# Scores of the memory layer by head pairs, over rotated keys laid out as diagonal blocks

### Which function is being tuned?

```python
def step(carry, inp):                      # over 32 segments of 32 tokens
    mem, z = carry
    q_s, k_s, v_s, qn_s, kn_s = inp        # q_s, k_s rotated; qn_s, kn_s not
    scores = jnp.einsum('bhnd,bhmd->bhnm', q_s, k_s) * SCALE
    scores = jnp.where(mask, scores, -jnp.inf)
    sdpa = jnp.einsum('bhnm,bhmd->bhnd', jax.nn.softmax(scores, axis=-1), v_s)
    sq = elu1(qn_s)
    num = jnp.einsum('bhnk,bhkv->bhnv', sq, mem)
    den = jnp.einsum('bhnk,bhk->bhn', sq, z)[..., None]
    mem_out = num / (den + 1e-06)
    out = beta * mem_out + (1.0 - beta) * sdpa
    sk = elu1(kn_s)
    prev_v = jnp.einsum('bhnk,bhkv->bhnv', sk, mem) / jnp.einsum('bhnk,bhk->bhn', sk, z)[..., None]
    mem = mem + jnp.einsum('bhnk,bhnv->bhkv', sk, v_s - prev_v)
    z = z + sk.sum(axis=2)
    return ((mem, z), out)
...
x = x + memory_layer(layernorm(x))         # layer 7 of 8; 4 x 1024 tokens, 16 heads of 64
x = x + _L1_ffn_ref(...)
```

### What was edited?

A new tile `keys_by` holds, for two slots, the rotated keys of each head pair as diagonal blocks: head 0 on partitions 0 to 63 of its columns, head 1 on partitions 64 to 127 of its own, zeros elsewhere. GpSimd clears it once, and two transfers per slot place the keys in it, issued between the `mates` of the next slot and the transfers of `mem_by`. `score` contracts over 128 rows and gives both heads of a pair at once, in one PSUM bank, and comes behind `prev` and `num` in TensorE's order. The wait for the evacuation of the slot before (`m1_ready`) goes from `score` to `prev`, and VectorE waits for `scored` where it waited for `recalled`.

```diff
--- before.py
+++ after.py
@@ -1891,6 +1891,7 @@
         t1, t2, mates = s.sb("t1", [P, 4 * P]), s.sb("t2", [P, 2, 4 * P]), s.sb("mates", [P, 2, 4 * P])
         rope_qk = s.sb("rope_qk", [P, 2, 2 * PB, P])
         el = s.sb("el", [P, 3, 2 * PB, P])
+        keys_by = s.sb("keys_by", [P, 2, 2, PB, P])
         mem = s.sb("mem", [P, NQ, BATCH, PB, E1])
         mem_by = s.sb("mem_by", [P, NQ, 2, BATCH, PB, E1])
         lift = s.sb("lift", [P, NQ, 2, QH * D])
@@ -1912,11 +1913,12 @@
         b_out = ps[:, UP + 2:UP + 4, OT:OT + 2 * P].rearrange("p c (d f) -> p c d f", f=P)
 
         names = ("rows_loaded", "gate_loaded", "loaded", "made", "g_ready", "setup", "xn_ready", "turned", "xt_ready", "proj_ready", "t2_ready", "mates_even", "mates_odd",
-                 "ab_used", "below_ready", "er_ready", "below_exp", "el_ready", "rope_ready", "lift_ready", "lifted", "scored", "recalled", "s1_ready", "rd_ready", "nm_ready",
+                 "ab_used", "below_ready", "er_ready", "below_exp", "el_ready", "rope_ready", "keys_even", "keys_odd", "lift_ready", "lifted", "scored", "recalled", "s1_ready", "rd_ready", "nm_ready",
                  "known", "u_ready", "den_ready", "dn_ready", "m1_ready", "p_ready", "share_ready", "own_gated", "rsum_ready", "pn_ready", "pt_ready", "pte_ready",
                  "upd_ready", "mem_ready", "placed_a", "placed_b", "placed_c", "placed_d", "weighed", "ot_copied", "out_ready", "x_ready", "stats")
         S = {n: s.sem(n) for n in names}
         mates_ready = (S["mates_even"], S["mates_odd"])
+        keys_placed = (S["keys_even"], S["keys_odd"])
         placed = (S["placed_a"], S["placed_b"], S["placed_c"], S["placed_d"])
 
 
@@ -1934,7 +1936,8 @@
             return ap.rearrange("p (k e) d -> p e k d", e=2)
 
         prev_view, num_view = (ps[:, bank, 0:QH * E1].rearrange("p (h d) -> p h d", d=E1) for bank in range(2))
-        score_view = both_banks(SC, PB * SEG)
+        score_of = ps[:, 0, SC:SC + 2 * PB * SEG].rearrange("p (e k t) -> p e k t", e=2, k=PB)
+        score_view = ps[:, 0, SC:SC + 2 * PB * SEG].rearrange("p (e x) -> p e x", e=2)
 
         def values_of(j):
             return lift[:, j % NQ, 0].rearrange("p (h d) -> p h d", h=QH)
@@ -1970,6 +1973,14 @@
                 sp.dma_start(cs[:], rope).then_inc(S["loaded"], 16)
                 sp.dma_start(wv_s[:], wv).then_inc(S["loaded"], 16)
                 sp.dma_start(wo[:], w_out.rearrange("(n f) d -> f n d", f=P)).then_inc(S["loaded"], 16)
+                def place_keys(k):
+                    sp.wait_ge(S["rope_ready"], k + 1)
+                    if k >= 2:
+                        sp.wait_ge(S["scored"], k - 1)
+                    for e in range(2):
+                        half = slice(D * e, D * e + D)
+                        sp.dma_start(keys_by[half, k % 2, e], rope_qk[half, k % 2, PB:2 * PB]).then_inc(keys_placed[k % 2], 16)
+
                 for k in range(N):
 
                     sp.wait_ge(S["t2_ready"], k + 1)
@@ -1977,12 +1988,15 @@
                         sp.wait_ge(S["rope_ready"], k - 1)
                     for odd in range(2):
                         sp.dma_start(mates[1 - odd:P:2, k % 2, :], t2[odd:P:2, k % 2, :]).then_inc(mates_ready[k % 2], 16)
+                    if k:
+                        place_keys(k - 1)
                     if 0 <= k - 4 < N - NQ:
                         j = k - 4
                         sp.wait_ge(S["mem_ready"], j + 1)
                         for e in range(2):
                             half = slice(D * e, D * e + D)
                             sp.dma_start(mem_by[half, j % NQ, e], mem[half, j % NQ]).then_inc(placed[j % NQ], 16)
+                place_keys(N - 1)
 
             @block.gpsimd
             def _(pool):
@@ -2008,7 +2022,8 @@
                 for e in range(2):
                     nc.gpsimd.memset(mem_by[D * e:D * e + D, :, e, :, :, D:E1], 1.0e-6).then_inc(S["made"], 1)
                 pool.wait_ge(S["made"], 16)
-
+                nc.gpsimd.memset(keys_by[:], 0.0).then_inc(S["made"], 1)
+                pool.wait_ge(S["made"], 17)
 
                 pool.wait_ge(S["share_ready"], 1)
                 for q in range(NQ):
@@ -2038,6 +2053,7 @@
                 def rotate(k):
                     if k >= 2:
                         pool.wait_ge(S["scored"], k - 1)
+                        pool.wait_ge(keys_placed[k % 2], 32 * (k // 2))
                     pool.wait_ge(S["ab_used"], k + 1)
                     pool.wait_ge(mates_ready[k % 2], 32 * (k // 2 + 1))
                     nc.gpsimd.tensor_tensor(rope_qk[:, k % 2].rearrange("p a b -> p (a b)"), t1[:], mates[:, k % 2, :], ALU.subtract).then_inc(S["rope_ready"], 1)
@@ -2131,11 +2147,9 @@
 
                 def score(j):
                     r = j % 2
-                    pe.wait_ge(S["rope_ready"], j + 1)
-                    if j:
-                        pe.wait_ge(S["m1_ready"], j)
-                    for_heads(lambda half, bank, blk, b, tok: nc.tensor.matmul(ps[tok, bank, SC + blk * SEG:SC + blk * SEG + SEG], rope_qk[half, r, blk, tok], rope_qk[half, r, PB + blk, tok],
-                                                                               start=True, stop=True, skip_group_check=True)).then_inc(S["scored"], 1)
+                    pe.wait_ge(keys_placed[r], 32 * (j // 2 + 1))
+                    for_pairs(lambda blk, b, tok: nc.tensor.matmul(score_of[tok, :, blk, :], rope_qk[:, r, blk, tok], keys_by[:, r, :, blk, tok],
+                                                                   start=True, stop=True, skip_group_check=True)).then_inc(S["scored"], 1)
 
                 def weigh(j):
 
@@ -2155,6 +2169,8 @@
 
                 def prev(j):
                     q, r = j % NQ, j % 3
+                    if j:
+                        pe.wait_ge(S["m1_ready"], j)
                     if j >= NQ:
                         pe.wait_ge(placed[q], 32 * (j // NQ))
                     for_pairs(lambda blk, b, tok: nc.tensor.matmul(ps[tok, 0, blk * 2 * E1:blk * 2 * E1 + 2 * E1], el[:, r, PB + blk, tok], mem_by[:, q, :, b, blk, :],
@@ -2229,12 +2245,12 @@
                     last.then_inc(S["turned"], 1)
                 pe.wait_ge(S["xt_ready"], 2 * BATCH)
                 pe.wait_ge(S["loaded"], 80)
-                pe.wait_ge(S["made"], 16)
+                pe.wait_ge(S["made"], 17)
                 for k in range(-1, N + 5):
                     if 0 <= k - 2 < N:
-                        score(k - 2)
                         prev(k - 2)
                         num(k - 2)
+                        score(k - 2)
                     if 0 <= k < N:
                         lift_values(k)
                     if 0 <= k - 4 < N:
@@ -2299,7 +2315,7 @@
 
                 def recall(j):
                     q, r = j % NQ, j % 2
-                    dve.wait_ge(S["recalled"], j + 1)
+                    dve.wait_ge(S["scored"], j + 1)
                     nc.vector.scalar_tensor_tensor(s1[:].rearrange("p (e k) t -> p e (k t)", e=2), score_view, SCALE, bc(mask[:].rearrange("p k t -> p (k t)"), 2),
                                                    ALU.mult, ALU.add).then_inc(S["s1_ready"], 1)
                     nc.vector.reciprocal(rd[:], prev_view[:, :, D]).then_inc(S["rd_ready"], 1)
```

### What does the profiler show before the change?

The page is one execution under the profiler, slowest core; times in us unless marked ns, Lnnn a source line. Parts: engine busy times, 40 slices in busy tenths (PEclk is TensorE's granted clock), DMA queues, the critical chain, the costliest instruction groups (busy, mean ns, idle before and its releaser), DMA issues. The chain is left out here.

```text
span 2512.5 us, 70853 instructions
## 1 busy us (share of the span) xinstructions
PE 2131.8 (85%) x26112; PEld 1526.2 (61%) x26112; DVE 1656.5 (66%) x5515; ACT 1473.8 (59%) x3704; POOL 1191.2 (47%) x1203
## 2 busy tenths in 40 slices
PE   6589948589955899898999977939999999999696
PEld 3289935379952333443343335937787888888396
DVE  6733347643346778787888854358888888888532
ACT  5466644266652355455455555627777777777464
POOL 2167745047653120120200003648988888888164
PEclk8689979779976799999999997969999999999798
DMA  4011120011126120111110001123443333343113
GB/s 138 34 42 48 49 84 1 34 34 49 48 90 173 64 52 21 52 33 39 38 47 21 21 6 50 48 78 103 113 111 105 110 108 112 106 113 105 43 46 96
DMA packets 99673, 167.45 MB, mean 67 GB/s; under 512 B 22345, under 2 KB 40456, under 8 KB 98056
## 3 DMA queue, kind: packets, MB, share of 16 engines
q1 hardware_dynamic: 85760, 135.11, 18.7%
q0 software_dynamic: 13568, 27.81, 3.7%
q10 hardware_dynamic: 8, 0.00, 0.0%
HBM read 65.19 MB, written 32.79 MB: 39 GB/s over the span
## 5 line engine op out<-in xcount | busy, mean ns | idle before, releaser
L1557 ACT ACTIVATE ca_pt<-ca_ps 128x512 f32<-128x512 f32 (+3 forms) x768 | 343.1, 492 | 307.2 <-PE ca_ps L1663 120.5
L734 PE MATMUL ffn_ps<-ffn_xst,ffn_up_w 128*128 128x128 f32 x3392 | 421.8, 278 | 0.2 <-issue 0.2
L734 PEld LDWEIGHTS ffn_ps<-ffn_xst,ffn_up_w 128*128 128x128 f32 x3392 | 403.9, 195 | 1.2 <-issue 1.2
L857 DVE TENSOR_TENSOR ffn_hid<-ffn_sg,ffn_ps 128x512 f32<-128x512 f32 x212 | 145.7, 687 | 356.8 <-PE ffn_ps L734 354.0
L576 POOL DMA_INDIRECT ffn_xs<-ffn_x,ffn_token_at x212 | 205.7, 970 | 281.9 <-DVE ffn_token_at L840 167.1
L1636 PE MATMUL ca_ps<-ca_stacks 72*128 72x512 bf16 (+3 forms) x768 | 221.2, 351 | 49.4 <-DVE ca_m_near L1792 34.4
L1791 DVE TENSOR_REDUCE ca_m_far<-ca_ps 128x1 f32<-128x128 f32 (+5 forms) x384 | 236.8, 617 | 31.0 <-PE ca_ps L1636 28.6
L581 POOL DMA_INDIRECT ffn_y<-ffn_ys,ffn_result_at x212 | 209.6, 988 | 98.2 <-DVE ffn_ys L863 88.1
L1659 PE MATMUL ca_ps<-ca_stacks 75*128 75x512 bf16 (+3 forms) x768 | 249.2, 342 | 8.0 <-ACT ca_pt L1557 4.5
L1792 DVE CUSTOM_DVE_ANT_0 ca_spill<-ca_ps,ca_bias_q 128x256 f32<-128x256 f32 (+1 forms) x512 | 200.4, 396 | 10.0 <-PE ca_ps L1636 8.8
L1481 POOL TENSOR_TENSOR ca_full<-ca_rot 128x512 f32<-128x512 f32 x12 | 15.3, 1275 | 389.2 <-DVEq L1745 389.2
(11 more groups left out here) (343 smaller groups left out, 4740.9 us busy)
## 6 DMA issues: line engine op xcount, KB each, us to landing
im_mates<-im_t SPq DMA_DIRECT2D x256, 128.0 KB, 2.1
im_mem_by<-im_mem SPq DMA_DIRECT2D x248, 130.0 KB, 2.4
ffn_got<-ffn_y SPq DMA_DIRECT2D x48, 256.0 KB, 5.7
ca_stacks<-scratch_q_piece SPq DMA_DIRECT2D x32, 288.0 KB
ca_stacks<-scratch_k_piece SPq DMA_DIRECT2D x48, 192.0 KB
ffn_x<-ffn_xn SPq DMA_DIRECT2D x32, 256.0 KB, 2.0
w_w<-in_L_ffn_experts_w_dram SPq DMA_DIRECT2D x2, 2048.0 KB, 11.7
ffn_xs<-ffn_x,ffn_token_at POOLq DMA_INDIRECT x212, 2.5
```

What stands on the lines that cost most here:

```text
L734: last = nc.tensor.matmul(ps[:, bank, j * P:j * P + P], up_w[:, n % WS, first + j * P:first + j * P + P], xst[:, n % 2, :], start=True, st ...
L1557: nc.scalar.activation(pt[:, i % 8, lo - c0:hi - c0], ps[:, tile_bank(i), lo - c0:hi - c0], ACT.Exp, scale=SCALE).then_inc(p_ready, 1)
```

### What were the times without the change?

| what | value |
|---|---|
| median of 3 runs | 2505.36 us (2498.46 to 2510.79) |
| the profiled execution's own time | 2514.24 us |
| its span | 2512.5 us |
| TensorE busy over the span | 2131.8 us (85%) |
| VectorE busy | 1656.5 us (66%) |
| ScalarE busy | 1473.8 us (59%) |
| GpSimd busy | 1191.2 us (47%) |
| score matmuls, first and last start | 1698.9 and 2332.0 us |
| mean granted TensorE clock | 0.907 |

### What was predicted before the run?

TensorE was taken to bound the stage that changes; 0.10 us saved in each of 128 slots gave 13 us off 2505 us, rounded with a little for the tile change saved to 2491 us, range 2479 to 2512.

### What happened to the run time?

The kernel needs nearly the same time, 0.34% more.

| what | before | changed |
|---|---|---|
| median | 2508.28 us (32 runs) | 2515.9 us (32 runs) |
| ratio, 95% interval | | 1.0034 [1.0021, 1.0046] |
| span of the profiled execution | 2512.5 us | 2511.1 us |
| first to last score matmul | 1698.9 to 2332.0, 633.1 us | 1690.4 to 2333.0, 642.6 us |

The change made the kernel slower by 0.34%, some 8.5 us (the ratio is one of means; the medians lie 7.6 us apart). The two profiled spans don't show it: the first score starts 8.5 us earlier in the changed kernel's profile, in front of everything that was changed. The stage itself is 9.5 us longer, and that is the number to follow.

What follows compares the result with a forecast made beforehand.

Steps and rivals of the forecast that it cites:

- What bounds the stage: The stage that changes: TensorE bounds it, busy 98.92 of 100 us, so time taken from its queue returns in all 128 slots.
- The size of the saving: Scores on TensorE: halved matmuls take 0.25 us instead of 0.35, saving 0.10 us a slot, 13 us over 128 slots.
- The step that failed: The scores' new wait for two key transfers: keys land at 2061.0, needed at 2061.7, so should mostly arrive in time.
- the slack: Between the keys' landing and the scores that use them: 0.7 us, less in the first 20 slots.
- The strongest way to the other side: Keys land 1 us later than reckoned, TensorE stands 0.3 us in each slot, net loss 26 us, 2531 us.
- the middle class: Whole kernel: time within 0.5% of before, chance 0.34; faster by over 0.5% had 0.50, slower 0.16.
- The load of the transfers: Two more key transfers per slot: memory transfers behind them pushed back 1.2 us, with most of two slots left; no cost counted.

### Why was the prediction wrong?

**What bounds the stage.** It was argued that TensorE bounds it, busy for 98.92 of 100 us at full clock. That held: with 0.13 us taken out of each slot's queue and no wait for keys, the kernel took 0.9951 of the time before.

**The size of the saving.** Forecast was 0.10 us a slot, from scores that shrink from 0.35 to 0.25 us by their columns. The undisturbed slot, one in which nothing came late, did shrink, by 0.13 us (4.94 to 4.81). With the new scores put ahead of the recalls they took just 0.25 us to the next start. Behind the recalls, where the change has them, they took 0.33 us, and the recall in front of them fell from 0.56 to 0.45 us: the extra time for passing to another tile shape fell to the scores and no longer to the recall. That the number came out near is in part luck. The runs point not to the columns but to the passages from one tile shape (the rows and columns of TensorE's array that a matmul takes) to another: six in a slot before the change, five with the new scores on either side of the recalls (4.81 us in both orders). With the scores behind the weighing there are six again, and with 8 score matmuls for 16 the slot took 4.95 us, as before the change. The Trainium skill, page "TensorEngine Tiling (Array Packing)", section "Key Properties", says that a change of tiling mode drains TensorE. The traces agree that it takes time: the same recall took 0.56 us with another shape behind it and 0.45 us with its own. With neither wait nor transfers the kernel gained 0.38% (9.5 us), as the rest of the 16 us went into waits: TensorE waited 10 us more for GpSimd's features and VectorE's evacuation than before.

**The step that failed.** It was said that the keys land 0.7 us before they are needed and "should mostly arrive in time", and the sum had nothing for those that don't. They were late in 38 of 128 slots. This is the main cause of the result: with the same transfers running, but TensorE multiplying a tile of zeros that nothing rewrites instead of waiting for them, the time went from 1.0034 to 0.9951 of the kernel before, 21 us (12 to 30 us by the intervals; the stage, from the first to the last score, was 19.5 us shorter). Without these 21 us the change would have been a gain of 12 us; with them it is a loss of 8.5 us. The timeline of the changed kernel adds up the same way: 16 us less for the shorter slot, and 25 us more between the recalls and the scores, against the 9.5 us by which the stage grew. Of the 4 us by which the median passed the top of the range, 3 lie in the kernel before, whose median was 2508.28 us and not the 2505.36 that was started from.

Two things were wrong in the reckoning. First, the slack. From the first key issue to the need, 3.4 us were reckoned; the undisturbed slot shows 2055.97 - 2053.30 = 2.67 us. The need comes earlier, since the slot is 0.13 us shorter, the two recalls take 0.91 us to the scores' start and not 1.1, and the load starts 0.11 us ahead of the first matmul. The issue comes later, 1.43 us after the first issue of the mates and not 1.12. The second key transfer starts 0.59 us after the first and lands 2.0 us later, at 2.6 us. That leaves under 0.1 us. Second, a median was used where the tail decides. In the profile of the changed kernel a key transfer lands after 1.9 us at the least, 2.0 in the median and 3.9 at the most, and a mates transfer after 1.9, 2.1 and 3.8; before, the mates' were 1.9, 2.1 and 3.6. So the trace of before already held the spread. TensorE runs in order and is full, so each late landing is lost time, and an early one gives nothing back.

The Trainium skill, page "DMA: Bandwidth & Descriptors", section "Anatomy of one DMA — SWDGE (gpsimd) path", gives a fixed cost of about 2 us for a transfer issued by GpSimd. These transfers are issued by SyncE, and their medians are near it (2.0 us keys, 2.1 us mates); it is the spread above the median, together with the slack that was gone, that cost the time.

**How the time depends on the slack.** Three places of the same scores in TensorE's order show it: ahead of the recalls the loads waited 88.5 us for keys and the kernel took 1.0217 of the time before; behind the recalls 28.5 us and 1.0034; behind the weighing 2.5 us and 1.001, where the undisturbed slot of 4.95 us left nothing to gain.

**The strongest way to the other side** was named rightly, keys that land late, but with its size as a steady delay of 0.3 us in each slot (2531 us). It was an uneven one: 28.5 / 128 = 0.22 us on average, up to 2.0 us at once. Its price was too high, and the ratio of 1.0034 fell into the middle class, within 0.5%, which had 0.34. A slack that rested on one median was still a thin ground for a chance of 0.50 of a gain over 0.5%.

**The load of the transfers** was reckoned as nothing. With the old scores and transfers that nobody reads the kernel took 1.0038 [1.0015, 1.0061], a cost of 4 to 15 us. With the new scores on a tile of zeros it took 0.9951 [0.9917, 0.9985] with the transfers and 0.9962 [0.9942, 0.9981] without them; there nothing is to be seen, but the intervals allow up to 7 us. So the load may cost 4 to 7 us in both or more in the first alone; which of the two stays open.

### What carries over to other kernels?

A transfer put between two steps of a full, in-order engine has to be costed by the tail of its landing, not by its median; ask for the least, the median and the most of a like transfer before it, and reckon the need at the pace that the change itself brings. Where the matmuls stand matters as much as how many there are: side by side with others of the same tile shape the new scores were worth 0.13 us a slot, elsewhere nothing, so count the passages from one tile shape to another in a slot. A change that shortens a full engine's work can uncover waits for its neighbours, and here these took about half of the saving.

### What did the hardware show that was not expected?

Late landings coincide with instruction loading. In the trace of the changed kernel a 16 KB instruction packet comes over the DMA engines about every 6 us. The DMA view of 2177.35 to 2177.5 us, while a key transfer was in flight whose scores waited 1.41 us for it (issued at 2175.57, landed at 2179.51 us; the row: queue, packets, MB, share of the time of 16 engines):

```profile
q8 instruction: 1, 0.02, 36.5%
q1 hardware_dynamic: 5, 0.01, 27.3%
```

Its record lasts 0.88 us. Pairing every slot's key transfers (from 1.3 to 2.6 us after the first issue) with the records of these packets gives:

| slots | number | TensorE's loads waited over 0.5 us | waits in all |
|---|---|---|---|
| with such a packet | 48 | 19 | 21.7 us |
| without | 80 | 5 | 6.8 us |

So three quarters of the waits fall into slots where instructions were being loaded. In the trace with the scores behind the weighing, 2.1 of the 2.5 us do too. This is a coincidence in time; no run changed the loading, so that it causes the delay is not shown.
